# Expert stages of a two-layer macaron block: the gelu's tile with its rows innermost

**Trace summary.** The page is one execution under the profiler, slowest core; times in us unless marked ns, Lnnn a source line. Parts: engine busy times, 40 slices in busy tenths (PEclk is TensorE's granted clock), DMA queues, the critical chain, the costliest instruction groups (busy, mean ns, idle before and its releaser), DMA issues. The chain is left out here.

```text
span 2607.8 us, 98628 instructions
## 1 busy us (share of the span) xinstructions
PE 2057.1 (79%) x43014; PEld 1336.9 (51%) x43014; DVE 1814.7 (70%) x3186; ACT 849.3 (33%) x1175; POOL 675.9 (26%) x1110
## 2 busy tenths in 40 slices
PE   6967649999999888978888898554555688888885
PEld 4642225555554465645665566354554355565564
DVE  5556758888888468546777776478888566776764
ACT  2233218777777712222222221031211221221210
POOL 4125621221112369210111110155554200000000
PEclk9978859999999989969999999677877799999997
DMA  2006932222222012000000000000000000000000
GB/s 74 0 1 223 326 106 75 75 74 75 75 69 73 11 44 50 0 2 3 4 4 4 4 4 4 8 1 1 1 0 1 2 3 12 12 12 12 12 12 19
DMA packets 80621, 97.02 MB, mean 37 GB/s; under 512 B 6033, under 2 KB 73266, under 8 KB 79602
## 3 DMA queue, kind: packets, MB, share of 16 engines
q1 hardware_dynamic: 79154, 90.50, 10.8%
q10 hardware_dynamic: 1088, 0.66, 0.1%
HBM read 49.19 MB, written 41.94 MB: 35 GB/s over the span
## 5 line engine op out<-in xcount | busy, mean ns | idle before, releaser
L867 DVE TENSOR_REDUCE mlaa_mx<-mlaa_maxp 128x1 f32<-128x512 f32 (+2 forms) x640 | 412.6, 687 | 77.4 <-PE mlaa_maxp L987 70.1
L815 ACT ACTIVATE mlaa_probs<-mlaa_expp 128x1024 f32<-128x1024 f32 x320 | 329.0, 1029 | 96.5 <-PE mlaa_expp L987 95.9
L1934 PE MATMUL window_oT<-ident,window_weighed 128*128 128x128 f32 x768 | 105.7, 308 | 147.3 <-DVE window_weighed L2155 147.3
L1557 DVE STREAM_TRANSPOSE moe_Bd<-moe_gat 128x512 f32<-128x512 f32 x128 | 125.5, 1054 | 97.5 <-PE moe_gat L1359 97.5
L1041 PE MATMUL mlaa_sump<-mlaa_probs,mlaa_v_aug 128*32 128x512 f32 (+3 forms) x2048 | 190.9, 446 | 0.0
L1557 DVE STREAM_TRANSPOSE moe_Bu<-moe_gat 128x512 f32<-128x512 f32 x128 | 128.0, 1041 | 82.0 <-PE moe_gat L1347 81.8
L1934 PEld LDWEIGHTS window_oT<-ident,window_weighed 128*128 128x128 f32 x768 | 103.9, 223 | 149.0 <-DVE window_weighed L2155 76.1
L1021 PE MATMUL mlaa_maxp<-mlaa_KS,mlaa_QS 64*128 64x512 bf16 (+3 forms) x1024 | 128.9, 310 | 45.5 <-DVE mlaa_select L894 27.5
L1429 PE MATMUL moe_big<-moe_Bd,moe_Ad 64*32 64x32 f32 x8192 | 119.3, 204 | 56.7 <-issue 52.2
L1557 DVE STREAM_TRANSPOSE moe_Ad<-moe_gat 128x512 f32<-128x512 f32 x128 | 125.4, 1054 | 52.7 <-PE moe_gat L1359 52.6
L1757 ACT COPY moe_Bu<-moe_big 128x1024 f32<-128x1024 f32 x64 | 64.8, 1013 | 295.6 <-PE moe_big L1376 295.6
(11 more groups left out here) (287 smaller groups left out, 4310.2 us busy)
## 6 DMA issues: line engine op xcount, KB each, us to landing
mlaa_QS<-mla_q SPq DMA_DIRECT2D x64, 256.0 KB, 2.7
mlaa_KS<-mla_k SPq DMA_DIRECT2D x64, 256.0 KB, 3.0
mla_q<-mlap_qpart SPq DMA_DIRECT2D x16, 384.0 KB, 2.6
mla_k<-mlap_kpart SPq DMA_DIRECT2D x16, 384.0 KB, 3.2
x<-in_L_attn_x SPq DMA_DIRECT2D x8, 512.0 KB, 8.1
mla_q<-mlap_qpart SPq DMA_DIRECT2D x16, 256.0 KB, 2.8
mla_q<-mlap_qspare SPq DMA_DIRECT2D x16, 256.0 KB, 2.7
mla_k<-mlap_kpart SPq DMA_DIRECT2D x16, 256.0 KB, 3.5
```

Of the source, the lines that this page charges most:

```text
L815: nc.scalar.activation(probs[s % 2][:, u, :], exp_ps[exps.buf[f"E{u}", s]][:, :], ACT.Exp)\
L867: nc.vector.tensor_reduce(out, max_ps[maxs.buf[f"M{u}", s]][:, :].rearrange("p (n k) -> p n k", n=n), AX.X, ALU.max).then_inc(max_free, 1)
L1557: nc.vector.transpose(out, src).then_inc(S["gat_read"], 1)
L1934: mm = nc.tensor.matmul(oT_ps[t // 4][:, t % 4, :], weighed[o % 3][:, t, :], ident[:, :], start=(o == 0 and t in (t0, 4)), stop=(o == WKEY ...
```

**Timings so far.**

| what | value |
|---|---|
| time, median of 3 (lowest to highest) | 2611.35 us (2608.93 to 2615.42) |
| the profiled execution's own time | 2609.74 us |
| its span | 2607.8 us |
| granted TensorE clock, mean of the span | 0.905 |
| PE (matmul) busy | 2057.1 us, 79% |
| PEld (weight load) busy | 1336.9 us, 51% |
| DVE busy | 1814.7 us, 70% |
| ACT busy | 849.3 us, 33% |
| POOL busy | 675.9 us, 26% |
| DMA queue q8, instructions | 337 packets, 5.52 MB |

**Reference program.**

```python
def kmoe(x_flat, W_router, A, B, scale, bias, d_in1, d_in2, d_out1, d_out2, top_k):
    logits = x_flat @ W_router.T
    vals, idx = jax.lax.top_k(logits, top_k)
    probs = jax.nn.softmax(vals, axis=-1)
    xs = x_flat.reshape(-1, d_in1, d_in2)
    Ag = A[idx]
    Bg = B[idx]
    Y = jnp.einsum('nkoi,nij,nkpj->nkop', Ag, xs, Bg)
    out = jnp.einsum('nkop,nk->nop', Y, probs).reshape(-1, d_out1 * d_out2)
    return out * scale + bias
...
h = kmoe(x_flat, W_up, A_up, B_up, scale_up, bias_up, 32, 32, 64, 64, 2)
h = jax.nn.gelu(h, approximate=False)
y = kmoe(h, W_down, A_down, B_down, scale_down, bias_down, 64, 64, 32, 32, 2)
```

**Change tried.** The gelu's tile `hT` has the order (o, m, n) in each partition where it had (m, n, o). The column `o` of a row's result then lies 64 elements (256 bytes) from the next one, and the 64 rows of one `o` lie side by side. The gelu writes with that step, the router's moving operand is contiguous, and the stationary operand of `down_right` is read with the step. Nothing else differs.

```diff
-        hT = [st.sb(f"hT{k}", [P, 2, 32, UO]) for k in range(2)]
+        hT = [st.sb(f"hT{k}", [P, UO, 2, 32]) for k in range(2)]
...
-                            mm = nc.tensor.matmul(z[to:to + 64, m, n % 8, :], hT[s % 2][rows, m, n, :],
+                            mm = nc.tensor.matmul(z[to:to + 64, m, n % 8, :], hT[s % 2][rows, :, m, n],
                                                   Bd[rows, m, n, :, :].rearrange("p k c -> p (k c)"), start=True, stop=True)
...
                         mm = nc.tensor.matmul(misc[c][to:to + 64, 0:64], tab["router_downT"][rows, o, :],
-                                              hT[s % 2][rows, :, :, o].rearrange("p m n -> p (m n)"),
+                                              hT[s % 2][rows, o, :, :].rearrange("p m n -> p (m n)"),
                                               start=(o < 2), stop=(o >= UO - 2))
...
-                nc.scalar.activation(hT[s % 2][:, :, 8 * u:8 * u + 8, :], big(("left", u), s)[:, :, :, :], ACT.Gelu)\
+                nc.scalar.activation(hT[s % 2][:, :, :, 8 * u:8 * u + 8].rearrange("p o m n -> p m n o"), big(("left", u), s)[:, :, :, :], ACT.Gelu)\
                   .then_inc(S["h_ready"], 1)
```

**Outcome.** Run time stayed within half a per cent, down by 0.36%.

| | before | after |
|---|---|---|
| median of 11 runs each, us | 2613.63 (2606.92 to 2618.54) | 2603.46 (2600.47 to 2609.26) |
| profiled execution, us | 2609.74 | 2605.71 |
| its span, us | 2607.8 | 2603.7 |
| PE busy, us | 2057.1 | 2037.7 |
| PEld busy, us | 1336.9 | 1319.4 |

The ratio of after to before is 0.9964, with a 95% interval of 0.9953 to 0.9976: some 10 us faster. The two profiles are 4.1 us apart, so they can place only part of it.

What follows compares the result with a forecast made beforehand. The prediction took TensorE to set the pace in the expert stages, with nothing changed outside them. Its sum was 2611.35 - 79.7 (router) + 40 (stepped loads) + 20 (longer rests) = about 2592 us, 2560 to 2622 in 8 cases of 10.

Steps and rivals of the forecast that it cites:

- The step between columns is why the router is slow; dense, it loses 79.7 us: Down router in the expert stages: with a dense moving operand it runs at the right products' rate, 79.7 us less TensorE work.
- The stepped weight loads add 40 us: Weight loads of the down right products: the step moved there adds 40 us, taken as half of the router's excess.
- Half of the net gain comes back as longer rests: TensorE behind the shorter router: instruction blocks come too slowly, so 20 us of the gain return as longer rests.
- the two rests it was read from: Behind the router: TensorE rests 0.93 us and 1.60 us waiting for "issue", at places some 128 matmuls apart.
- The gelu has room even at twice the time: The gelu's write with a step: ScalarE is 33% busy and has room even at twice the time.

**Why the prediction was right in its direction and wrong in its size.**

The forecast was 2592 us, 19 us below the time before; measured were some 10 us (ratio 0.9964, 0.9953 to 0.9976).

The main cause of the measured outcome: the change takes 26.6 us net from TensorE's work, and in the steady steps of the expert stages that time turns into waits for TensorE's own instructions. The ten steady steps measured took 643.9 us before and 644.7 us after, while PE was busy 11.7 us less and waited 9.3 us less for VectorE, and its waits for instructions rose from 63.5 to 85.1 us. (With the gelu's write alone stepped, and with the up products' loads alone stepped, the same ten steps took 645.0 and 644.5 us and the time did not change, so a difference of 1 us is nothing.) Only the first steps of the two stages, where a router runs without the slowed right products, kept a gain in the profiles: 5.1 us together. The other 5 us or so of the measured 10 could not be placed, since the two profiled executions lie only 4 us apart.

- *The step between columns is why the router is slow; dense, it loses 79.7 us.* Right: it fell from 155.0 to 72.6 us, 82.4 us, and as far with the router's operand alone made dense. The Trainium skill, "SBUF — State Buffer", section "Door 1: The DMA port swizzle", says that an access which moves on to another line of 16 bytes pays a penalty; both slowed groups here step by 256 bytes and agree. That rule of the Trainium skill would not tell this step from one of 128 bytes, which cost the up products 1.2 ns per record where 256 bytes cost the right products of the down half 13.6 ns.
- *The stepped weight loads add 40 us.* This is the term that failed most: they added 55.8 us, 68% of what the router lost. The 40 was half of an unknown, taken without a row. These 15.8 us are more than the whole miss of some 9 us; the other two terms, each off by 3 to 4 us, went the other way.
- *Half of the net gain comes back as longer rests, since instruction blocks come too slowly.* The mechanism was right, and the two rests it was read from fit a spacing of 128 records (they stand 254 apart, with a third rest between them). The share was a guess: with the net at 26.6 us instead of 40, some 10 us arrived instead of 20, so about 16 of 26.6 came back. That half was near is luck, since the two sides differ: of the 82 us that the dense router alone saves, 25 arrived (ratio 0.9902), and of the 54 us that the stepped loads alone add, 33 arrived.
- *The gelu has room even at twice the time.* Right: its write went from 1.03 to 1.97 us with that alone changed, and the ratio was 1.0007 (0.9994 to 1.002). In the kernel after, nobody waits for it either.

What limits the gain was visible before. Pauses of mostly 0.5 to 1.8 us stood every 128 matmul records in the fast groups, 63.5 us in the ten steps, and a steady step is some 2000 records in 64 us: 32 ns each, 4.1 us for 128. Behind a pause the blocks came mostly every 3.3 to 4.2 us. With so small a margin, work taken out of the groups between the pauses could not come through in full. That it is the count of instructions was shown in two ways. In the kernel after, 77 of the 83 pauses of over 0.45 us in the ten steps (one place that waits for VectorE left out) end 1.2 to 1.6 us after a packet of 256 instructions has landed. And with 60 of the router's 64 columns left out of it, the ten steps fell by 61.6 us where those matmuls had been busy for 42.5 us and had waited for instructions for 7.1. Slowing the up products, where pauses are many, by 10.0 us left the time where it was as well (0.9988, 0.9977 to 0.9999).

The two halves of the change do not add up: the dense router alone gave about -25 us, the stepped loads alone about +33 us, the gelu nothing, and the change -10 us. I explain it by the supply, which lets little through of what the dense router saves, and so leaves the slowed right products room to hide in. The traces fit: dense alone, the router itself waits 28.6 us for instructions, in the change 12.0, and these 16.6 us are near the 18 us that separate the sum of the halves from the change. No run tried this by itself. One thing stays open: the mean granted clock of the steady stretches was 0.99 and 0.98 before and 0.98 and 0.97 after (of 2.4 GHz), which may have cost a few microseconds in that one profile.

**What to carry to other kernels.**

Where TensorE runs many small matmuls, count its instructions as well as its busy time: pauses marked "issue" that come every 128 matmul records with their loads mean that a faster matmul buys mostly a longer pause (here 25 of 82 us arrived), while fewer instructions buy time. Before a step is moved from one operand of TensorE to the other, price it on both sides: here the loads kept 68% of what the moving side had lost. An engine's own slower write matters only if somebody waits for it, and one run with that alone changed settles it.

**What the runs showed of the hardware.**

- A step of 256 bytes between float32 columns: as the moving operand 37.8 ns for a record of 64*64 by 64x64 against 17.7 ns dense (155.0 and 72.6 us over 4096); as the stationary operand 32.0 against 18.4 ns (131.1 and 75.3 us).
- A step of 128 bytes in the loads of 32*32 weights: 14.8 against 13.6 ns (121.1 and 111.1 us over 8192). I had expected half of what the step of 256 bytes over 64 columns cost (13.6 ns); it was a tenth of that.
- ScalarE's write of 128x1024 float32 with a step of 256 bytes: 1959 ns against 1025 ns.
- A block of 256 TensorE instructions arrived mostly every 3.3 to 4.2 us (3.75 in the middle) while TensorE waited for it; the instruction queue moved 16.4 KB for each, and TensorE went on 1.2 to 1.6 us after the packet had landed.
